# Two MoE layers on one core: the second layer with a dense quarter of the tokens and rows scattered into slot order

**Profiler page.** How to read it: one execution, slowest core, us unless ns; L and a number is a source line. 1 busy time by engine, 2 the same in 40 slices (tenths; PEclk the granted TensorE clock), 3 DMA queues, 4 the chain that set the end, 5 groups by cost and what they waited for, 6 DMA issues and landing times. The chain is left out here.

```text
span 437.1 us, 7013 instructions
## 1 busy us (share of the span) xinstructions
PE 285.5 (65%) x1809; PEld 245.9 (56%) x1809; DVE 251.7 (58%) x880; ACT 165.1 (38%) x532; POOL 236.0 (54%) x259
## 2 busy tenths in 40 slices
PE   1929859998798789778872182346685656555710
PEld 0929737887677678667761062246585545444610
DVE  5868945886786777678882756922232222222317
ACT  3519724645445455435551250013233222322310
POOL 4999382476576577467733220245565465565520
PEclk9999968999999999999995555559868898999965
DMA  4593251233233224225521401044343443444334
GB/s 121 196 303 81 97 212 70 86 131 116 97 123 124 98 87 159 85 82 160 168 79 41 169 34 61 1 168 151 144 181 144 149 174 145 155 170 148 123 133 179
DMA packets 27086, 56.22 MB, mean 129 GB/s; under 512 B 5568, under 2 KB 12672, under 8 KB 26800
## 3 DMA queue, kind: packets, MB, share of 16 engines
q1 hardware_dynamic: 21872, 45.41, 28.2%
q0 software_dynamic: 4992, 10.23, 8.2%
q10 hardware_dynamic: 192, 0.23, 0.2%
HBM read 16.93 MB, written 8.26 MB: 58 GB/s over the span
## 5 line engine op out<-in xcount | busy, mean ns | idle before, releaser
L1322 DVE SCALAR_TENSOR_TENSOR wraw<-xn,psum 128x256 f32<-128x256 f32 x39 | 16.4, 421 | 94.2 <-ACT xn L799 68.9
L588 POOL DMA_INDIRECT xg<-xrows,gi x39 | 37.7, 967 | 51.7 <-ACT gi L720 28.7
L614 POOL TENSOR_TENSOR rh<-c2ve,neghalf 128x8 f32<-128x8 f32 (+1 forms) x23 | 34.1, 1483 | 45.4 <-DVE c2ve L1282 43.4
L1046 PE MATMUL psum<-yx,blocks 128*128 128x128 f32 x312 | 50.5, 313 | 6.2 <-ACT yx L789 5.9
L1046 PEld LDWEIGHTS psum<-yx,blocks 128*128 128x128 f32 x312 | 45.0, 222 | 9.2 <-ACT yx L789 4.2
L564 POOL DMA_INDIRECT xg<-xrows,gidx x39 | 40.1, 1028 | 18.2 <-issue 11.1
L600 POOL DMA_INDIRECT yrows<-yx,si x39 | 38.5, 986 | 14.8 <-issue 10.7
L575 POOL DMA_INDIRECT yrows<-yx,sidx x39 | 39.3, 1008 | 12.5 <-issue 8.7
L949 PE MATMUL psum<-yx,blocks 128*128 128x256 f32 (+1 forms) x184 | 45.2, 369 | 1.1 <-DMA blocks<-rec 1.1
L942 PE MATMUL psum<-blocks,x1T 128*128 128x128 f32 x156 | 29.7, 319 | 18.4 <-DVE x1T L1325 14.5
L942 PEld LDWEIGHTS psum<-blocks,x1T 128*128 128x128 f32 x156 | 24.3, 222 | 22.0 <-ACT yx L776 13.7
(11 more groups left out here) (200 smaller groups left out, 708.7 us busy)
## 6 DMA issues: line engine op xcount, KB each, us to landing
blocks<-rec SPq DMA_DIRECT2D x39, 384.0 KB
blocks<-rec SPq DMA_DIRECT2D x23, 523.0 KB
blocks<-yrows SPq DMA_DIRECT2D x8, 512.0 KB, 5.3
blocks<-wd SPq DMA_DIRECT2D x23, 128.0 KB
wraw<-in_L_attn_w_up SPq DMA_DIRECT2D x1, 2048.0 KB, 18.5
x<-in_L_attn_hidden_states SPq DMA_DIRECT2D x4, 256.0 KB, 4.8
rec<-in_L_ffn_w_gate SPq DMA_DIRECT2D x1, 1024.0 KB, 17.8
rec<-in_L_ffn_w_up SPq DMA_DIRECT2D x1, 1024.0 KB, 9.6
```

Of the source, the lines that this page charges most:

```text
L588: g.indirect_dma_start(xg2[:, b, :], None, xrows[l], bass.IndirectOffsetOnAxis(ap=gi2[:, b:b + 1], axis=0))\
L614: g.tensor_tensor(rh[:, 0:n], c2ve[:, 0:n], neghalf[:, 0:n * NH].rearrange("p (h k) -> p h k", h=n), ALU.pow).then_inc(s_rh, 1)
L1046: ins = t.matmul(bank[4 + b][:, o:o + P], r2buf[:, b, o:o + P], xT2[:, b, :], start=True, stop=True)
L1322: v.scalar_tensor_tensor(gg2[:, b], th2[:, b], 1.0, both[:, 0], ALU.add, ALU.mult).then_inc(s_gg, 1)
```

**Starting point.**

| what | value |
|---|---|
| time, median of three runs | 439.93 us (436.3 to 441.73) |
| the profiled execution: its time, its span | 438.9 us, 437.1 us |
| busy of the span: PE, PEld, DVE, ACT, POOL | 65%, 56%, 58%, 38%, 54% |
| mean granted TensorE clock | 0.866 |
| indirect gathers of layer two (line 588), count and mean | 39, 967 ns |
| indirect scatters of layer two (line 600), count and mean | 39, 986 ns |
| matmul passes of gate and up (line 1046), count and busy | 312, 50.5 us |

**Computes.**

```python
x = x + _L0_attn_ref(_layernorm(x), ...)        # layer one: eight small cells, top 2 of 8
x = x + _L0_ffn_ref(_layernorm(x), ...)         # layer two:

def _L0_ffn_ref(x, router_w, w_gate, w_up, w_down):
    D, H, E = 128, 256, 8
    xt = x.reshape(-1, D)
    logits = xt @ router_w.T
    topk_vals, topk_idx = jax.lax.top_k(logits, 2)
    g = jax.nn.sigmoid(topk_vals)
    g = g / (g.sum(axis=-1, keepdims=True) + 1e-10)
    out = jnp.zeros_like(xt)
    for e in range(E):
        ge = jnp.sum(jnp.where(topk_idx == e, g, jnp.zeros_like(g)), axis=-1)
        h = jax.nn.silu(xt @ w_gate[e]) * (xt @ w_up[e])
        out = out + ge[:, None] * (h @ w_down[e])
    return out.reshape(x.shape)
```

**Patch.** Layer two is done in two ways. The first quarter of the tokens (4 of the 16 columns, `DN`) goes through all eight experts densely, straight from the transposed activations, and its results are added with weights that are zero where the expert wasn't picked. The other three quarters are routed. The permutation, `gidx` and `sidx` are gone from layer two: the slot of each pair is used as it is, and 24 indirect DMAs scatter the normed rows (12 columns, from two copies of the rows, one for each of the two picks) into a DRAM array in slot order. Each row carries its pair number as a 129th element; the array is filled ahead with zeros and with spare row numbers. SyncE then loads tiles of 128 rows in order into a ring of 12, and 31 tiles are processed in unrolled code. The expert's matrices are read in place from SBUF as the moving side, their address in a register that TensorE loads from the list of experts; the rows are the stationary side, and the hidden values are transposed ahead of the down product. The result rows are scattered by the pair number in the 129th element.

```diff
+DN = TT // 4
+LNT = (NT, (TOPK * (NTOK - DN * P) + E * (P - 1)) // P)
+FROM = (0, DN)
+R2I, R2G, R2H, R2Y = 12, 2, 3, 4
...
 SyncE, early:
+            sp.wait_ge(s_fid, 2)
+            xsv = xslots.rearrange("(j p) d -> p j d", p=P)
+            sp.dma_start(xsv[:, :, 0:D], zrow[:].unsqueeze(1).to_broadcast([P, N2, D])).then_inc(s_fill, 16)
+            sp.dma_start(xsv[:, :, D:D + 1].bitcast(U32), fid[:].unsqueeze(2), allow_slow_non_contiguous=True).then_inc(s_fill, 16)
...
 SyncE, layer two:
-            sp.wait_ge(s_x1[1], 4)
-            sp.dma_start(xrows[1].rearrange("(p i) d -> p i d", i=TT), x1[:]).then_inc(s_rows[1], 16)
-            sp.wait_ge(s_exp[1], 1)
+            sp.wait_ge(s_disp, 16 * TOPK * (TT - DN))
             sp.wait_ge(s_late, 80)
-            def load2(u, b):
...
+            for j in range(N2):
+                if j >= R2I:
+                    sp.wait_ge(s_xtp[1], j - R2I + 1)
+                    sp.wait_ge(s_scat2[(j - R2I) % R2Y], 16 * ((j - R2I) // R2Y + 1))
+                sp.dma_start(xin2[:, j % R2I, :], xslots[j * P:(j + 1) * P, :]).then_inc(s_in2[j % R2I], 16)
             load_pairs(1)
...
 GpSimd:
+            def second_rows(c):
+                pool.wait_ge(s_x1[1], c + 1)
+                g.tensor_copy(rows2[:, (c - 1) * DN:c * DN, 0:D], x1[:, quarter(c), 0:D]).then_inc(s_rows2, 1)
...
+            for k in range(TOPK):
+                for i in range(DN, TT):
+                    c = TOPK * i + k
+                    g.indirect_dma_start(
+                        xslots, bass.IndirectOffsetOnAxis(ap=slotu[:, c:c + 1], axis=0),
+                        (rows2[:, i - DN, :] if k else x1[:, i, :]), None).then_inc(s_disp, 16)
+            for j in range(N2):
+                pool.wait_ge(s_yb, j + 1)
+                pool.wait_ge(s_in2[j % R2I], 16 * (j // R2I + 1))
+                g.indirect_dma_start(
+                    yrows[1], bass.IndirectOffsetOnAxis(ap=xin2[:, j % R2I, D:D + 1].bitcast(U32), axis=0),
+                    yb2[:, j % R2Y, :], None).then_inc(s_scat2[j % R2Y], 16)
...
 TensorE:
+            def dense_in(n):
+                e, c, p = n // CH, n % CH, dense_set(n)
+                at_least(pe, s_dhh, n if n >= CH * E - 2 else n - 1)
+                for g, col in enumerate((GATE, UP)):
+                    ins = t.matmul(GUd[p][g], rec2[:, e, col + c * P:col + (c + 1) * P],
+                                   x1T[:, 0:DN, :].rearrange("p i t -> p (i t)"), start=True, stop=True)
+                ins.then_inc(s_dg, 1)
+            def dense_down(e):
+                pe.wait_ge(s_dhh, CH * (e + 1))
+                at_least(pe, s_dacc, e - 1)
+                for i in range(DN):
+                    for c in range(CH):
+                        ins = t.matmul(Yd[e % 2][:, i, :], hhd[e % 2][:, c, i * P:(i + 1) * P],
+                                       rec2[:, e, DOWN + c * D:DOWN + (c + 1) * D], start=(c == 0), stop=(c == CH - 1))
+                ins.then_inc(s_dy, 1)
             for q in range(4):
                 route_transposes(1, q)
                 route_logits(1, q, router)
+                if q in (0, 3):
+                    dense_in(min(q, 1))
             route_rank(1)
-            route_perm(1)
...
+            for e in range(1, E - 1):
+                for c in range(CH):
+                    dense_in(CH * e + c)
+                dense_down(e - 1)
+            pe.wait_ge(s_exp[1], 1)
+            expert_of = {0: pe.value_load(expert[1][0:1, 0:1], min_val=0, max_val=E - 1)}
+            def loop2(s):
+                if 0 <= s + 2 < N2:
+                    j = s + 2
+                    pe.wait_ge(s_in2[j % R2I], 16 * (j // R2I + 1))
+                    at_least(pe, s_xts, j)
+                    t.transpose(XT2, xin2[:, j % R2I, 0:D], ident[:]).then_inc(s_xtp[1], 1)
+                if 0 <= s < N2:
+                    pe.wait_ge(s_xts, s + 1)
+                    at_least(pe, s_hh, s - R2G + 1)
...
+                    t.matmul(GU2[s % R2G], xT2[:, s % R2Y, :],
+                             rec2[:, bass.ds(expert_of[s], 1), GATE:GATE + 2 * I].rearrange("p a n -> p (a n)"),
+                             start=True, stop=True).then_inc(s_g, 1)
+                if 0 <= s < N2 - 1:
+                    expert_of[s + 1] = pe.value_load(expert[1][0:1, s + 1:s + 2], min_val=0, max_val=E - 1)
+                if 0 <= s - 2 < N2:
+                    j = s - 2
+                    pe.wait_ge(s_hh, j + 1)
+                    at_least(pe, s_hts, j)
+                    for c in range(CH):
+                        ins = t.transpose(HT2[:, c * P:(c + 1) * P], hh2[:, j % R2H, c * P:(c + 1) * P], ident[:])
+                    ins.then_inc(s_htp, 1)
+                if 0 <= s - 3 < N2:
+                    j = s - 3
+                    pe.wait_ge(s_hts, j + 1)
+                    at_least(pe, s_yb, j)
...
+                    for c in range(CH):
+                        ins = t.matmul(Y2, hT2[:, j % R2H, c * P:(c + 1) * P],
+                                       rec2[:, bass.ds(expert_of[j], 1), DOWN + c * D:DOWN + (c + 1) * D].rearrange("p a n -> p (a n)"),
+                                       start=(c == 0), stop=(c == CH - 1))
+                    ins.then_inc(s_y[1], 1)
+            for s in range(-2, N2 + 3):
+                loop2(s)
+                if s in (-2, 0):
+                    dense_in(CH * E - 2 if s < 0 else CH * E - 1)
+                if s in (-1, 2):
+                    dense_down(E - 2 if s < 0 else E - 1)
...
 VectorE, for each expert of the dense quarter and each half c of the hidden values:
+                v.scalar_tensor_tensor(ggd[:, n % 2], thd[:, n % 2], 1.0, GUd[p][0], ALU.add, ALU.mult).then_inc(s_dgg, 1)
+                v.tensor_tensor(hhd[e % 2][:, c], GUd[p][1], ggd[:, n % 2], ALU.mult).then_inc(s_dhh, 1)
+                for i in range(DN):
+                    ins = v.scalar_tensor_tensor(xres[:, i, :], Yd[e % 2][:, i, :], wden[:, i, e:e + 1], xres[:, i, :], ALU.mult, ALU.add)
```

**Effect.** The edit saved 6.8% of the run time.

| | before | after |
|---|---|---|
| time, median | 440.3 us (434.8 to 444.1) | 408.7 us (404.2 to 411.7) |
| ratio, 95% interval | | 0.932 (0.926 to 0.938) |
| the profiled execution, its span | 437.1 us | 401.6 us |
| layer one's results are first added (its end, as taken here) | 242.3 us | 236.4 us |
| slots known (the cast behind them starts) | 272.6 us | 267.9 us |

The change made the kernel faster by 31.6 us in the medians. The ratio is of fast runs alone, without those more than 1.5% above the fastest of their kernel, and so is not quite the quotient of the medians. The profiled execution after took 403.4 us, the shortest of this kernel's executions.

A forecast was written before the change was run, and what follows sets the result against it. It took GpSimd's gather and scatter per tile, plus waits, to bound the old loop. Loop start near 311 us, tiles 68, fill 4, end near 385, then about 17 give a 402 us span; time 404 us, range 388 to 426.

The forecast's parts named there:

- What bounded the old loop: Layer two's old tile loop, 3.3 us per tile: no engine full, GpSimd's gather and scatter about 1.25 us each, plus waits.
- The 24 scatters: Ahead of layer two's first tile: 24 row scatters at 1.25 us each make 30 us, all landing before it.
- The start of the loop: Layer two's first tile: near 311 us, after scatters from 276 us and about 5 us for landing and first load.
- The tile: New tile loop on PE: 512 columns and five products of 128, about 2.2 us per tile at the full clock.
- The fill: Tile loop of layer two: 4 us on top of the 68 us for 31 tiles.
- The dense product ahead of the routing: Between the router's products: one dense product holds PE some 3.4 us at the half clock, so scatters start near 276 us.
- The end behind the last down product: Behind the tile loop: last scatter (2.2 us) and load (3.9 us) stay on the path; about 17 us, before 19.
- the strongest way to be slower: PE stays at the half clock: tiles of 3.8 us, loop start near 325 us, time about 465 us; slower overall 0.07.
- The stretch of the tiles: Layer two's tile loop: from near 311 us to near 385 us, 31 tiles at 68 us plus a fill of 4.

**Why the prediction was right in its time and wrong in some of its steps.**

**The main cause.** The kernel is 7% faster because the indirect gather of each tile is gone from GpSimd. The old kernel with nothing but its gathers replaced by plain loads (and its tile loop written out, which by itself brought 1.0 us) took 84.5 us for its 39 tiles and not 127.3, and 391.6 us in all beside 445.0. The changed kernel with one gather per tile put back, whose rows nobody reads, took 3.35 us per tile again, and 465.3 us in all: its tiles took 40 us longer, and its first tile came 8 us later, of which the gather isn't shown to be the cause. Of the 64.7 us that the tiles lost, 42.8 are the gathers (127.3 to 84.5), 17.3 then the eight tiles fewer at 2.17 us, and about 5 all the rest: straight code, matrices read in place, rows as the stationary side. Against that stand 36.6 us more between the slots and the first tile, where 24 scatters and the dense products were put.

**What bounded the old loop** was said rightly: GpSimd's gather and scatter of every tile, and waits of some us. But two DMAs at 1.25 us make 2.5 us of a tile's 3.3; the rest was left to the waits, without a cause. It isn't the hardware loop: written out, the kernel took 0.995 (0.990 to 1.001) of its time. The Trainium skill ("Runtime: NRT & Kernel Launch", Instruction fetch mechanics) says that a taken branch out of the window of loaded code stalls the engine; the traces here show no such cost for this loop, 128.3 us with the branch and 127.3 without. The waits come with runs of indirect DMAs that follow each other 0.3 us apart: they were there in all three kernels with a gather and a scatter per tile, and not in the new loop's steady part, where GpSimd pauses 0.68 us.

**The 24 scatters** were priced at 30 us before they land; they took 30.2 us (268.84 to 299.05).

**The start of the loop was the first step that failed.** It was put 35 us behind the start of the scatters (276 to 311 us), with the dense products just fitting beside them, done in 35 to 40 us. Measured, the first tile came 53.3 us behind the slots, 18 us more. With the scatters left out it came 41.4 us behind the slots: so 6 us of the 18 are the dense stage itself, which is longer than the scatters (6.3 us per expert at the full clock, where 5 to 6 were put down, and a granted clock of only 0.83 in its first 20 us). The other 12 us are the step that was missing: the scatters held the dense stage up. ScalarE went on 14.4 us and VectorE 9.1 us after the ends of the products that they waited for. Without scatters these waits vanish; with a pause behind every scatter too, the first tile comes at 42.7 us and the kernel takes 404.8 us, 0.902 (0.894 to 0.910) of the time before, where the changed kernel took 0.932 (0.926 to 0.938). Moving the code of both engines by 64 instructions didn't move the waits.

**The tile was the second.** It was sized at 2.2 us and takes 1.64. Most of the difference is the three transposes: they were priced like products of 128 columns, 0.25 us each, and take 0.11. The rest is the rate of the products: 512 columns were priced at 1.00 us, from a row of the kernel before, and gate and up took 0.86. That nothing would be lost between them was right: TensorE was busy 39.6 of 40 us. Over 31 tiles the error is 31 x 0.56 = 17 us to the other side.

**The fill was the third.** It was put at 4 us. The tiles took 63.6 us and 31 x 1.64 is 50.8, so 13 us were spent beside the steady pace. The products of the eighth expert and the down product of the seventh, 7.8 us of TensorE, run there, and the sum had no term for them.

**The rest held.** The dense product ahead of the routing was expected to move the slots by 3.4 us and moved them by 1.2. The end behind the last down product was put at 17 us and took 16.8. TensorE didn't stay at the half clock, which was named as the strongest way to be slower: the granted clock was 0.84 from 270 to 290 us, 0.89 to 330 and 1.00 to 370. (The sum of that case didn't fit itself: at the 10.2 us per expert that it used, six experts take 61 us, and it put the loop only 49 us behind 276.)

**The number owes much to luck.** The stretch of the tiles was put at 74 us (311 to 385) and took 63.6, the start at 35 and took 53.3, the slots came about 2 us earlier than expected, and layer one was 5.9 us shorter in the profile after by its own variation. Together that is +18.3 - 10.4 - 2.2 - 5.9 - 0.2 = -0.4 us, on a span predicted at 402 us and measured at 401.6. The median is 408.7 us, as that profile was of a short execution.

**What stays open.** What in the chip delays a signal of TensorE while GpSimd issues indirect DMAs isn't shown; the runs show when it happens, and that it isn't the place of the code on the two waiting engines. The trace narrows it down: the updates of the semaphores for the two products that ended at 284.05 and 285.77 us stand in it only at 293.17 and 300.17, and each waiting engine starts 0.02 us later. So the engines weren't slow to wake; the update was late. (Ends of products are modelled in the profile, so it can't tell a late update from a late end.) VectorE's signals were prompt meanwhile: TensorE went on at 295.69 after VectorE's end at 295.64. Nor is it shown what sets the delay off. In all three profiles with the burst of scatters the long waits are for products that ended 15 us or more into it, near the thirteenth scatter, where the rows begin to come from their second copy. With the pause the second copy was scattered too, and nothing was held up. What the dense quarter itself is worth wasn't tried: no run left it out.

**What to carry to other kernels.**

An indirect DMA on GpSimd inside a tile loop can cost more than its issue (here 1.7 us per tile, put back into the changed kernel, where its issue takes 1.26): look whether other engines wait for signals already given while GpSimd issues without a pause. Rows can be put in order once, ahead of the loop, and loaded plainly in it; and a burst of indirect DMAs beside other work may go better slowed down, here 24 scatters every 1.57 us in place of every 1.26. When a sum comes out right, still compare its terms with the trace: here two were 17 and 18 us off, and a third 9.

**What was not expected of the hardware.**

- In bursts of indirect DMAs issued every 1.26 us (0.96 and a gap of 0.30), ScalarE and VectorE went on 9 to 18 us after the end of the product that they waited for in the dense stage; with one every 1.57 us there, or every 1.64 us in the loop, no such wait was seen. The first twelve scatters of the burst, at the same pace, held nobody up for more than 3 us.
- An f32 transpose of 128 columns takes TensorE 0.11 us at the full clock, half of a product of 128 columns (0.22), and is one record and not two.
